# Expert items of at most 128 rows: first layer with the rows stationary, and items numbered by kind

**Profiler page.** The page is one execution under the profiler, slowest core; times in us unless marked ns, Lnnn a source line. Parts: engine busy times, 40 slices in busy tenths (PEclk is TensorE's granted clock), DMA queues, the critical chain, the costliest instruction groups (busy, mean ns, idle before and its releaser), DMA issues.

```text
span 1030.5 us, 17303 instructions
## 1 busy us (share of the span) xinstructions
PE 912.1 (89%) x5713; PEld 799.7 (78%) x5714; DVE 731.2 (71%) x1381; ACT 450.5 (44%) x785; POOL 310.7 (30%) x152
## 2 busy tenths in 40 slices
PE   2998998999887998998998858999999999999970
PEld 2876887888666887777878648998999999999960
DVE  7895977766486787897576988865855954555683
ACT  3232755544123343214231145756665665564650
POOL 4243000100000356212111015544644543444453
PEclk9999999999989999999999979999999999999985
DMA  7221100100295422111201108865775775656634
GB/s 249 82 64 60 41 0 1 42 1 1 66 407 201 142 91 64 60 42 60 85 1 62 62 19 292 302 233 187 262 264 197 253 256 191 216 187 221 222 127 146
DMA packets 47229, 140.58 MB, mean 136 GB/s; under 512 B 6577, under 2 KB 6958, under 8 KB 46926
## 3 DMA queue, kind: packets, MB, share of 16 engines
q1 hardware_dynamic: 36930, 124.69, 34.4%
q10 hardware_dynamic: 5772, 10.12, 2.9%
q0 software_dynamic: 4480, 5.14, 1.9%
HBM read 118.18 MB, written 21.75 MB: 136 GB/s over the span
## 4 chain that ended last, share of the span: by engine, by line
PE 63%; DVE 17%; issue 7%; POOL 6%; ACT 2%; DMA 2%; DVEq 1%; ACTq 0%; POOLq 0%; SPq 0%
PE bank L770 52%; PE bank L876 7%; DVE stats L1135 2%; POOL wsp L435 2%; POOL BIG L435 2%; DVE BIG L1128 2%; POOL BIG L467 1%; DVE X L1711 1%; DVE XT L1128 1%; DVE HB L1598 1%; DMA BIG<-og_rows,slot 1%; POOL HB L443 1%; DVE X L1601 1%; PE bank L1048 1%; DMA X<-in_x 1%
## 5 line engine op out<-in xcount | busy, mean ns | idle before, releaser
L770 PE MATMUL bank<-BIG 128*128 128x256 f32 (+4 forms) x1443 | 246.0, 329 | 1.2 <-DVE HB L1665 1.2
L770 PEld LDWEIGHTS bank<-BIG 128*128 128x128 f32 (+2 forms) x1443 | 216.8, 189 | 25.1 <-DVE HB L1665 1.4
L431 POOL TENSOR_TENSOR wsp<-raw,wsp 128x1024 fp32r<-128x1024 f32 x36 | 89.5, 2504 | 434.2 <-ACT wsp L482 434.2
L770 PE MATMUL bank<-wsp,BIG 128*125 128x512 f32 (+1 forms) x612 | 150.7, 395 | 5.1 <-DVE BIG L1128 3.4
L770 PEld LDWEIGHTS bank<-BIG,wsp 128*128 128x128 f32 x1080 | 132.0, 190 | 6.6 <-issue 3.1
L770 PE MATMUL bank<-BIG,wsp 128*128 128x256 f32 x1080 | 132.9, 281 | 3.9 <-DVE wsp L1128 2.9
L770 PEld LDWEIGHTS bank<-wsp,BIG 128*125 128x125 f32 (+1 forms) x612 | 111.9, 186 | 31.4 <-issue 4.6
L482 ACT ACTIVATE wsp<-raw 128x1024 fp32r<-128x1024 f32 x112 | 115.0, 1057 | 44.4 <-PE bank L770 39.0
L770 PE MATMUL bank<-wsp,XT 128*125 128x512 f32 x480 | 117.2, 404 | 3.6 <-DVE XT L1128 2.0
L435 POOL TENSOR_TENSOR wsp<-raw,wsp 128x1024 fp32r<-128x1024 f32 x36 | 86.7, 2409 | 108.2 <-ACT wsp L482 108.2
L770 PEld LDWEIGHTS bank<-wsp,XT 128*125 128x125 f32 x480 | 90.3, 190 | 27.4 <-DVE XT L1128 2.8
(11 more groups left out here) (254 smaller groups left out, 1109.4 us busy)
## 6 DMA issues: line engine op xcount, KB each, us to landing
raw<-in_wmoe SPq DMA_DIRECT2D x38, 1024.0 KB, 4.9
U<-in_wmoe SPq DMA_DIRECT2D x19, 1024.0 KB, 4.8
raw<-in_wstat SPq DMA_DIRECT2D x36, 512.0 KB, 3.4
HB<-in_wmoe SPq DMA_DIRECT2D x18, 1024.0 KB, 4.8
xg_rows<-BIG SPq DMA_DIRECT2D x1, 6656.0 KB, 23.5
og_rows<-BIG SPq DMA_DIRECT2D x1, 6144.0 KB, 39.1
BIG<-gate_rows ACTq DMA_DIRECT2D x32, 156.5 KB, 3.2
Z<-xg_rows SPq DMA_DIRECT2D x9, 512.0 KB, 5.5
```

The costliest lines, as they stand in the source:

```text
L431: pool.tensor_tensor(low, raw[:, slot, :], hi.bitcast(F32), ALU.subtract).then_inc(weight_lo, 1)
L770: last = pe.matmul(o_, l, r, start=start and n == 0 and m == 0, stop=stop and n == len(terms) - 1 and m == 2)
```

**Timings so far.**

- time, median of 3 runs (range): 1036.05 us (1033.78 to 1039.02)
- the profiled execution: time, span: 1032.37 us, 1030.5 us
- busy: TensorE, VectorE, ScalarE, GpSimd: 912.1, 731.2, 450.5, 310.7 us
- expert items, about: 624 us to 996 us of the span
- from the fetch of one item's rows to the next, items 0 to 8: 32.6, 46.1, 35.0, 45.6, 34.9, 45.5, 45.7, 45.7 us

**Computes.**

```python
hid = gelu(einsum('nd,edf->nef', hf, W1) + b1, approximate=False)   # 512 -> 2048
expert_stack = einsum('nef,efd->ned', hid, W2) + b2                 # 2048 -> 512
gathered = take_along_axis(expert_stack, idx_flat[:, :, None], axis=1)
mixed = sum(gathered * gates_flat[:, :, None], axis=1)
return x + mixed
```

**Modification.** A narrow item's first layer keeps the rows stationary (128 of them) and streams the weights, 12 matmuls of 256 columns for a unit instead of 24. Its output has rows on the partitions; ScalarE copies it to SBUF, TensorE turns it by two transposes, and gelu and the high and low halves are then made of 128 columns for each half instead of 256. The turn of unit TURN[m] stands behind unit m in the order. A narrow item's output copy and store are one tile instead of two. Items are numbered wide ones first, then narrow ones, each kind in a loop of its own on TensorE, ScalarE and VectorE; expert 0 keeps item 0 even where it is narrow. The slot arithmetic on VectorE changes with that.

```diff
+        def turned_rows(q):
+            return ps[2 + q % 4][:, 0:256].rearrange("p (a n) -> p a n", a=2)
+        def plain_rows(q):
+            return rows_all[:, q % 3, 0:256].rearrange("p (a n) -> p a n", a=2)
...
 # ScalarE
+            def gelu(i, e, q, c):
+                for f in range(2):
+                    b = ps[2 + q % 4][:, c * f:c * f + c]
+                    ins = act.activation(b, b, ACT.Gelu, bias=b1e[:, bass.ds(e * 16 + (2 * q + f), 1)])
+                ins.then_inc(gelu_done, 1)
+            def store_rows(i, tiles):
+                act.wait_ge(ys_done, i + 2)
+                act.dma_start(og_rows[bass.ds(i * SLOTS, 128 * tiles), :].rearrange("(h p) n -> p h n", p=128),
+                              ysf[:, 0:tiles, :]).then_inc(og_in, 16)
+            def narrow_item(i):
+                e = act.value_load(items[0:1, bass.ds(i, 1)], min_val=0, max_val=NX - 1)
+                for m, (kind, q) in enumerate(ORDER):
                     if kind == "h":
                         act.wait_ge(h_full, i * 8 + (q + 1))
-                        for f in range(2):
-                            b = halves(2 + q % 4)[:, f, :]
-                            ins = act.activation(b, b, ACT.Gelu, bias=b1e[:, bass.ds(e * 16 + (2 * q + f), 1)])
-                        ins.then_inc(gelu_done, 1)
+                        copy(plain_rows(q), ps[2 + q % 4][:, 256:512].rearrange("p (a n) -> p a n", a=2), rows_copied)
+                    else:
+                        act.wait_ge(o_used, i * 8 + (q + 1))
+                    if m == PER_ITEM - 1:
+                        act.wait_ge(xg_sent, 32 * NT)
+                        act.wait_ge(og_in, i * 16 + 16)
+                        copy(ysf[:, 0, :], ps[0][:, :], ys_done)
+                    if m > 2:
+                        hi_item(i, m + DEEP)
+                    if m in TURN:
+                        act.wait_ge(h_turned, i * 8 + (TURN[m] + 1))
+                        gelu(i, e, TURN[m], 128)
+                    if m <= 2:
+                        hi_item(i, m + DEEP)
+                    if (kind, q) == ("h", 7):
+                        gathered(i * 2 + 2)
+                store_rows(i, 1)
+            with act.Fori(0, short_first) as i:
+                narrow_item(i)
+            with act.Fori(short_first, n_wide) as i:
...
+                store_rows(i, 2)
+            with act.Fori(n_wide, n_items) as i:
+                narrow_item(i)
...
 # TensorE; wide_item is item(i, 2) of before
+            def narrow_item(i):
+                pe.wait_ge(xc_lo, i * 2 + 2)
+                for m, (kind, q) in enumerate(ORDER):
+                    wh, wl = unit(i, m)
+                    if kind == "h":
+                        three(ps[2 + q % 4][:, 256:512],
+                              [(XC[:, 0, kc, 0:128], XC[:, 1, kc, 0:128], wh[:, kc, :], wl[:, kc, :])
+                               for kc in range(KD)], True, True).then_inc(h_full, 1)
+                        if q == 7:
+                            gather(i * 16 + 16)
+                    else:
+                        second(i, q, wh, wl, 1)
+                    if m in TURN:
+                        t = TURN[m]
+                        pe.wait_ge(rows_copied, i * 8 + (t + 1))
+                        for f in range(2):
+                            last = pe.transpose(turned_rows(t)[:, f, :], plain_rows(t)[:, f, :], ident[:, :])
+                        last.then_inc(h_turned, 1)
...
-            with pe.Fori(1, n_items) as i:
-                wide = pe.value_load(items[0:1, bass.ds(i + (NI + 2), 1)], min_val=0, max_val=1)
-                with pe.If(wide > 0):
-                    item(i, 2)
-                with pe.Else():
-                    item(i, 1)
+            with pe.Fori(1, n_wide) as i:
+                wide_item(i)
+            with pe.Fori(n_wide, n_items) as i:
+                narrow_item(i)
...
 # VectorE, slots: the part ahead of gsv
-            did(dve.tensor_tensor_scan(cum[:, 2, :], ones[:, 0:NX].bitcast(F32), cum[:, 1, :], 0.0, ALU.mult, ALU.add))
-            settle()
-            did(dve.tensor_tensor(cbase, cum[:, 2, :], cum[:, 1, :], ALU.subtract))
-            settle()
-            did(dve.tensor_scalar(cslot, cbase, float(SLOTS), None, ALU.mult))
...
+            did(dve.tensor_scalar(n_of, n_jump, -127.5, None, ALU.is_lt))
+            settle()
+            did(dve.tensor_tensor(n_of[:, 0:1], n_of[:, 0:1], short, ALU.subtract))
+            settle()
+            did(dve.tensor_tensor(w_of, cum[:, 1, :], n_of, ALU.subtract))
+            did(dve.tensor_tensor_scan(n_sum, ones[:, 0:NX].bitcast(F32), n_of, 0.0, ALU.mult, ALU.add))
+            settle()
+            did(dve.tensor_tensor_scan(w_sum, ones[:, 0:NX].bitcast(F32), w_of, 0.0, ALU.mult, ALU.add))
...
+            did(dve.scalar_tensor_tensor(n_jump, n_jump, w_sum[:, NX - 1:NX], w_base, ALU.add, ALU.subtract))
+            did(dve.tensor_scalar(w_slot, w_base, float(SLOTS), None, ALU.mult))
+            settle()
+            did(dve.scalar_tensor_tensor(beyond, beyond, float(SLOTS), n_jump[0:TP, :].unsqueeze(1).to_broadcast(shape),
+                                         ALU.mult, ALU.mult))
...
+            settle()
+            did(dve.tensor_tensor(gsv, gsv, beyond, ALU.add))
...
 # VectorE, items
+            def hidden_halves(i, q, b, c):
+                dve.wait_ge(gelu_done, i * 8 + (q + 1))
+                dve.tensor_copy(HD[:, q % 3, 0, :, 0:c], b).then_inc(hd_hi, 1)
+                dve.wait_ge(hd_hi, i * 8 + (q + 1))
+                minus(HD[:, q % 3, 1, :, 0:c], b, HD[:, q % 3, 0, :, 0:c], hd_lo)
+            def narrow_item(i):
+                for m, (kind, q) in enumerate(ORDER):
+                    if m in TURN:
+                        hidden_halves(i, TURN[m], turned_rows(TURN[m]), 128)
+                    if m % 2:
+                        odd_low(i, m)
...
+TURN = {1: 0, 2: 1, 3: 2, 5: 3, 7: 4, 9: 5, 11: 6, 12: 7}
```

More of the change, by code:

```diff
@@ L244, in gnn_moe @@
         eq1 = hf[0:TP, 1080:1120].rearrange("p (a n) -> p a n", a=NT)
-        cbase, cslot = hf[0:128, 1120:1128], hf[0:128, 1264:1272]
-        ntok = hf[0:1, 1272:1280]
+        n_of, w_of, w_sum, n_sum, w_base, w_end, w_slot, n_jump = [hf[0:128, 1172 + NX * n:1180 + NX * n] for n in range(8)]
+        short = hf[0:128, 1240:1241]
         marked = uf[0:1, 0:800].rearrange("p (a c n) -> p a c n", a=2, c=NS)
         present = uf[0:1, 1024:1424].rearrange("p (c n) -> p c n", c=NS)
[L250 to L253, removed]
+        ele = hf[0:1, 1300:1300 + (NI + 1) * 2 * NX].rearrange("p (a n) -> p a n", a=NI + 1)
+        last_of = hf[0:1, 1600:1600 + 2 * NX]
+        behind = hf[0:1, 1620:1620 + NI + 1]
+        beyond = hf[0:TP, 1640:1680].rearrange("p (a n) -> p a n", a=NT)
         g3 = hf[0:TP, 1700:1700 + NT * 3 * NX].rearrange("p (a n) -> p a n", a=NT)
@@ L262, in gnn_moe @@
         sel16 = hf[0:TP, 1270:1290].bitcast(F16).rearrange("p (a n) -> p a n", a=NT)
-        first_wide = spans[0:1, 0, 0:1]
+        first_narrow = spans[0:1, 0, 0:1]
         xg = zf[:, 0:1024].rearrange("p (a n) -> p a n", a=2)
@@ L308, in gnn_moe @@
         xc_hi, xc_lo = sem("xc_hi"), sem("xc_lo")
+        rows_copied, h_turned = sem("narrow_rows_copied"), sem("narrow_rows_turned")
         h_full, gelu_done, hd_hi, hd_lo = sem("h_full"), sem("gelu_done"), sem("hd_hi"), sem("hd_lo")
@@ L721, in _ @@
             act.wait_ge(items_ready, 1)
+            def gelu(i, e, q, c):
[7 more added lines that the diff above has]
+                              ysf[:, 0:tiles, :]).then_inc(og_in, 16)
             n_items = act.value_load(items[0:1, NI + 1:NI + 2], min_val=1, max_val=NI)
-            with act.Fori(0, n_items) as i:
+            n_wide = act.value_load(items[0:1, NI + 2:NI + 3], min_val=1, max_val=NI)
+            short_first = act.value_load(first_narrow, min_val=0, max_val=1)
+            def narrow_item(i):
                 e = act.value_load(items[0:1, bass.ds(i, 1)], min_val=0, max_val=NX - 1)
@@ L727, in _ @@
                         act.wait_ge(h_full, i * 8 + (q + 1))
-                        for f in range(2):
-                            b = halves(2 + q % 4)[:, f, :]
-                            ins = act.activation(b, b, ACT.Gelu, bias=b1e[:, bass.ds(e * 16 + (2 * q + f), 1)])
-                        ins.then_inc(gelu_done, 1)
+                        copy(plain_rows(q), ps[2 + q % 4][:, 256:512].rearrange("p (a n) -> p a n", a=2), rows_copied)
[18 more added lines that the diff above has]
+            with act.Fori(short_first, n_wide) as i:
+                act.nop().then_inc(rows_copied, 8)
+                e = act.value_load(items[0:1, bass.ds(i, 1)], min_val=0, max_val=NX - 1)
+                for m, (kind, q) in enumerate(ORDER):
+                    if kind == "h":
+                        act.wait_ge(h_full, i * 8 + (q + 1))
+                        gelu(i, e, q, SLOTS)
                     else:
@@ L741, in _ @@
                         gathered(i * 2 + 2)
```

(127 more changed lines are left out.)

**Outcome.** Run time went down by 1.4%.

| | before | after |
|---|---|---|
| time, median (range) | 1034.91 us (1031.8 to 1039.02), 4 runs | 1020.72 us (1018.08 to 1022.11), 4 runs |
| profiled execution: time, span | 1032.37, 1030.5 us | 1021.28, 1019.2 us |
| busy: TensorE, VectorE, ScalarE, GpSimd | 912.1, 731.2, 450.5, 310.7 us | 884.8, 703.0, 444.4, 329.1 us |

The ratio of the times is 0.9857, with a 95% interval of 0.9816 to 0.9899: 14.2 us less, where 1022 us was forecast. The two profiled executions lie 11.1 us apart and not 14.2, since that of after came to the slot arithmetic 3.15 us later (613.04 against 609.89 us, the start of the combining step on VectorE, the last that both kernels share), through stages that the change doesn't touch; counted from there to the end of the span the difference is 14.45 us (420.6 against 406.2 us).

What follows compares the result with a forecast made beforehand. The prediction took ScalarE to become the bound of a narrow item, at about 31 us. Terms: -12 (three later narrow items), -2 (item 0), +1.3 (slot arithmetic), -1 (tail), about -14 us; 1036 - 14 = 1022 us, range 1009 to 1031.

Steps and rivals of the forecast that it cites:

- TensorE bounds an item, and the change takes 10 us of it: Narrow item: TensorE, busy for all of 34.92 us, would need an estimated 25.2 us, almost 10 us less.
- ScalarE becomes the bound at about 31 us: Narrow item: ScalarE some 28.7 us plus waits, VectorE near 26; about 31 us, so three items give 4 us each.
- Item 0 gives 2 us: Narrow item 0, starting on cold buffers while DMA is at its busiest, would gain perhaps 2 us.
- Nothing between the items: Passage from one item to the next: the forecast sum had no term for it.
- Slot arithmetic +1.3 us: On the chain ahead of item 0: about six more dependent steps of 0.2 us, plus 1.3 us.
- Tail -1 us: End of the kernel: the last item copies and stores one tile instead of two, minus 1 us.
- The strongest way to a slower kernel: Narrow items: copies queue behind ScalarE's weight copies, TensorE waits; 36 us an item, kernel about 1041 us; slower given 0.06.

**Why the prediction was right in its sum and wrong in three of its terms.**

**Main cause.** The kernel became 14.2 us faster (1034.9 to 1020.7 us) because the three narrow items that run last take 27.2 us each instead of 35.1, 23.7 us together: TensorE bounds an item (the kernel's unit of work, 256 row slots of one expert; an item is narrow if at most 128 are filled), and its first layer needs 96 matmuls instead of 192. With all narrow items put back to the old form, numbering and loops left as changed, the kernel took 1033.5 us, and with only item 0 put back 1011.5 us (in both with the two forms of item 0 exchanged in TensorE's program, of which below): 21.9 us between the two, so that nearly all of the 23.7 comes from the new form and not from the new order of the items. Some 9 us of that gain were lost again, by a long jump that the change laid between item 0 and item 1.

**TensorE bounds an item, and the change takes 10 us of it: right.** The estimate was 25.2 us of TensorE for a new narrow item; its busy time is 25.7 to 25.8 us, with 1.3 us of waits in the 27.05.

**ScalarE becomes the bound at about 31 us: wrong, the step that failed.** It was sized at 28.7 us plus waits, and VectorE near 26. ScalarE is busy for 24.3 us and VectorE for 22.2, and TensorE goes on setting the pace, so three items gave 7.9 us each and not 4. The 28.7 came from adding mean durations. Neighbouring instructions of ScalarE overlap in the records: the same addition for the old narrow item gives about 27.7 us where its busy time was 24.80. The trace before said so already, in a column that the sum left out. Besides, the table load, 1.3 us an item, fell away: ScalarE loads tables twice in this stage, both times in item 0, and before it did so in each item. The long path of a hidden block through ScalarE, TensorE, ScalarE and VectorE costs only those 1.3 us, as the turned block has mostly two or three units of time ahead of its use. The waits that are left stand at both ends of an item: at its start, where the order leaves one unit (0.17 and 0.77 us), and at its end, where VectorE makes a half of a weight unit, 2.5 us, before it takes up the last hidden block (0.39 us).

**Item 0 gives 2 us: wrong.** It took 39.4 us for 37.1. The new form isn't to blame: in the changed program item 0 took 39.3 us in the old form too, and without the long jump behind item 0 the two forms gave 1010.4 and 1011.5 us, which can't be told apart. The new form does have a stop of its own there: TensorE waits 5.13 us for ScalarE's first copy of rows, ahead of which ScalarE stands still for 2.74 us, released by nothing that the profile shows, and loads a table for 1.28. From 635 to 640 us it works at the half clock, where before it had the full one:

```profile
637.21 0.69 PE L1167 MATMUL bank<-ident,rows 128*128 128x128 f32 x2 [5.13 <-ACT rows L491]
635.00:640.00 5.00, 2.79 (x13) 2.80 (x14) 1.61 (x3) 2.09 (x3) 0.20 (x1) 0.50 1.03 401
```

```profile
635.00:640.00 5.00, 4.43 (x32) 3.98 (x31) 3.69 (x5) 4.40 (x8) 2.40 (x1) 1.00 1.02 419
```

But the old form, without that stop, comes no sooner to its end. Both forms wait early for the ninth unit of weights, asked for at 626.7 us and used by ScalarE at 635.6 before, at 628.7 and 639.6 after, when DMA was busy at a share of 1.0 from 635 to 645 us. GpSimd issues the scatter of the rows until 7.7 us after item 0's first matmul, where it was done 3.2 us after it before, and so shares the DMA engines with that fetch longer; 1.4 us of the later end is the longer slot arithmetic, for which the scatter waits. That this is the cause of the 2 us was not tried.

**Nothing between the items: missing from the sum, the largest miss.** Between item 0 and item 1 TensorE stood still for 6.4 us and then ran 72 matmuls in 11.4 us instead of 8.3, the clock at 0.50. Item 0's narrow form now stood first in TensorE's program and the wide form, 336 matmuls with its pick (the 40 matmuls that fetch its rows), behind it, to be jumped over. With the two exchanged, so that the form that runs stands last, the gap was 0.16 us and the kernel took 1010.4 us. With the jump kept but made over 40 matmuls, 0.58 us and 1012.1 us. With nothing but this exchange in the old kernel, a gap of 7.45 us appeared there and it went from 1035.9 to 1044.1 us. So a long jump at this place is shown to be the cause. That the time goes into fetching the code behind it is only argued. For it speaks the DMA queue for instructions, which moved two packets of some 16 KB in the 6.5 us of the gap, one from 669 us on and one from 672, beside 1.82 MB of weights:

```profile
q1 hardware_dynamic: 472, 1.82, 78.6%
q10 hardware_dynamic: 144, 0.26, 10.9%
q8 instruction: 2, 0.03, 2.1%
```

With the two forms exchanged it moved none from 655 to 668 us. In the gap of the old kernel with the forms exchanged, though, it moved only one, begun before 667 us, and TensorE started at 671.07.

The Trainium skill, "Runtime: NRT & Kernel Launch", section "Instruction fetch mechanics", says that instructions are fetched ahead in sequence, in blocks of 16 KiB, and that a taken branch whose target isn't within the window of two such blocks must fetch it first. The traces agree for forward jumps at this place: over 336 matmuls they cost 6.4 and 7.45 us, over 40 matmuls 0.58 us. The jumps back at the end of each wide item, over 296 multiplications and transposes, show no such gap, and there the measurement decides: those go to code that has run already, and in seven items of the old kernel, from 712 to 990 us, the queue moved nothing.

How long a jump must be is open. In the old kernel TensorE leaves item 1 over the arm for narrow items, 248 multiplications and transposes that hadn't run yet, and item 2 starts after 0.93 us, put down to GpSimd's half of a weight unit, with DMA at a share of 0.88.

**Slot arithmetic +1.3 us: right in size, but made up for. Tail -1 us: right in size, the reason not shown.** From the combining step, the last that both kernels share, to the finished slots VectorE takes 3.63 us instead of 2.20, +1.4; the chain of waits in order of time has in it:

```profile
613.04 0.18 DVE cum L1869
...
616.50 0.17 DVE slot L1909
```

Yet item 0's first matmul came 14.4 us after the combining step, for 15.5 before. The long jump had moved: before, the form that runs stood last, and TensorE took the jump at the head of item 0, where its first pick matmul came 2.0 us after the last rows were ready. In the changed program nothing is to be jumped over there, and it comes 0.05 us after them:

```profile
617.39 0.68 DVE L1205 TENSOR_TENSOR BIG<-Z,BIG 125x512 fp32r<-125x512 f32 x1
618.12 6.41 PE L1097 MATMUL bank<-BIG 125*128 125x256 f32 x40 [5.50 <-DVE BIG L1205]
```

In the old kernel with the forms exchanged it is the same 0.05 us, and item 0 starts 13.7 us after the combining step. So the old order paid 2 us for its jump at the head, and the new one 9.3 us for the one behind. The tail became 1.1 us shorter, 33.1 us for 34.2. That the one tile less did it isn't shown: with all narrow items in the old form, and so two tiles copied and stored, the tail was 32.8 us.

**The sum.** Forecast: -12 - 2 + 1.3 - 1 = -14. Measured: -23.7 + 2.3 + 9.3 - 1.1 - 1.1 = -14.3. The time was forecast to within 1.3 us by luck, because the errors cancelled: 11.7 us too little gain for the later narrow items, 13.6 us too little loss in and behind item 0, and 2.4 us too much ahead of it. The strongest way to a slower kernel, TensorE waiting in order behind ScalarE, cost 1.3 us an item and never came near the 36 us that it was given.

**What to carry to other kernels.**

Size an engine's load by its busy time in a stretch, and check the sum of durations against it for the old code before using it for the new: the overlap was 3 us in 28 for the old item and 4 for the new, enough to name the wrong bound. Where a branch is taken once and both arms are long, put the arm that usually runs last, where the program goes on from. The long jump then stands at the head of the branch, where TensorE had to wait 5.5 us for VectorE anyway, and not between two stretches of dense work; here that was worth 8 to 10 us of 1020. And when a time comes out as forecast, check the terms all the same.

**What the runs showed of the hardware.**

- A jump over 336 matmuls between two items stopped TensorE for 6.4 and 7.45 us while DMA was at a share of 0.92 and 0.84; one over 40 matmuls for 0.58 us. At the head of item 0, where TensorE was waiting for VectorE and DMA was at a share of 0.12 or less, the same jump delayed it by 0.06 to 2.0 us in four kernels.
- From 609 to 620 us the queue for instructions moved 2 or 3 packets in each of those four kernels, and 0 or 1 in the three that don't jump there.
- Idle for 6.4 us, TensorE came back at a granted clock of 0.50, which cost another 3 us on the next 72 matmuls.
- DMA carried 338 GB/s at a share of 0.94 through the new narrow items, each of which takes the same bytes in 27.05 us instead of 34.92, and the profile puts no wait of TensorE there down to weights. GpSimd's weight halves took 2.8 to 3.2 us there, where the old narrow items had them at 2.4 to 2.65, and it was busy for 24.1 us of the 27.05: it has little room left if the item shrinks further.
